# The last 96 gate and up columns of the routed experts repacked into 128-wide stationary tiles

## The edit

For the routed experts alone, the last 96 columns of gate and of up are laid out anew. The last 64 of gate and the last 64 of up form one stationary tile of 128 (six matmuls into the gate bank). The other 32 of gate and 32 of up form a tile whose left half is the high part and whose right half is the low part (four matmuls into the up bank: two full, two with the left half alone); its two halves are then added. So the last hidden tile takes 10 matmuls for 12, twice per expert. The order of the steps is changed so that both of these steps come last, as fifth and sixth. ScalarE and VectorE get more, narrower instructions in those two steps, the weights are split in three pieces for one, and the rows of the down weights are loaded in two parts to match. The shared expert stays as it was.

```diff
@@ -1655,7 +1656,13 @@
     def region(self, k):
 
         at, mid = 2 * self.cols * k, 2 * self.cols * k + 2 * self.gu_cols
-        return (self.split[:, at:mid].rearrange("p (l t g f) -> p l t g f", l=2, t=self.DT, g=2),
+        cut = at + 4 * self.DT * (self.F - self.rest + self.tail)
+        if k:
+            gu = (self.split[:, at:cut].rearrange("p (l t n) -> p l t n", l=2, t=self.DT),
+                  self.split[:, cut:mid].rearrange("p (t n) -> p t n", t=self.DT))
+        else:
+            gu = self.split[:, at:mid].rearrange("p (l t g f) -> p l t g f", l=2, t=self.DT, g=2)
+        return (gu,
                 self.split[:, mid:at + 2 * self.cols].rearrange("p (l t d) -> p l t d", l=2, t=self.FT))
 
     def region_flat(self, k):
...
+    def expert_pieces(self, n):
+
+
+        (rgu, rdn), (gu, dn) = self.views((n + 1) % 2), self.expert(n)
+        r, f = self.rest, self.FT - 1
+        whole, last = self.F - self.rest, self.F - self.tail
+        (main, narrow), n = gu, 2 * (self.rest - self.tail)
+        return [
+            (rgu[:, :, :, 0:whole],) + tuple(main[:, l, :, 0:2 * whole].rearrange("p t (g f) -> p t g f", g=2)
+                                             for l in range(2)),
+            (rgu[:, :, :, last:],) + tuple(main[:, l, :, 2 * whole:].rearrange("p t (g f) -> p t g f", g=2)
+                                           for l in range(2)),
+            (rgu[:, :, :, whole:last],) + tuple(narrow[:, :, n * l:n * (l + 1)].rearrange("p t (g f) -> p t g f", g=2)
+                                                for l in range(2)),
+            (rdn[:, 0:f], dn[:, 0, 0:f], dn[:, 1, 0:f]), (rdn[0:r, f], dn[0:r, 0, f], dn[0:r, 1, f])]
...
-    K = [FT * len(c) for c in COLS]
+    STEPS = [[(c, f) for c in cols for f in range(FT - 1)] + [(c, FT - 1) for c in cols] for cols in COLS]
+    K = [len(steps) for steps in STEPS]
...
@@ -1817,17 +1851,33 @@
                     pe.wait_ge(x_hi, XN[i + 1])
                     pe.wait_ge(x_lo, XN[i + 1])
                 for j in range(K[i]):
-                    c0, cw = COLS[i][j // FT]
-                    f = j % FT
+                    (c0, cw), f = STEPS[i][j]
                     q = GU[i] + j
                     need(pe, hf_ready, q - 1)
-                    for g, bank in ((0, GB), (1, UB)):
-                        m = 0
+                    gate, up = psum[GB + q % 2], psum[UB + q % 2]
+                    parts = [(dt, l, r) for dt in range(DT) for l, r in PARTS]
+                    x = [x_view(i, r)[:, :, c0:c0 + cw] for r in range(2)]
+                    if not is_expert(i):
+                        for g, bank in ((0, gate), (1, up)):
+                            for m, (dt, l, r) in enumerate(parts):
+                                last = mm(bank[0:FW[f], 0:cw], gu[:, l, dt, g, f * P:f * P + FW[f]], x[r][:, dt],
+                                          start=(m == 0), stop=(m == len(parts) - 1))
+                    elif f < FT - 1:
+                        for g, bank in ((0, gate), (1, up)):
+                            for m, (dt, l, r) in enumerate(parts):
+                                at = FULL * g + f * P
+                                last = mm(bank[:, 0:cw], gu[0][:, l, dt, at:at + P], x[r][:, dt], start=(m == 0),
+                                          stop=(m == len(parts) - 1))
+                    else:
+                        main, narrow = gu
+                        for m, (dt, l, r) in enumerate(parts):
+                            mm(gate[:, 0:cw], main[:, l, dt, 2 * FULL:], x[r][:, dt], start=(m == 0),
+                               stop=(m == len(parts) - 1))
+                        mm(up[:, 0:cw], narrow[:, 0], x[0][:, 0], start=True, stop=False)
                         for dt in range(DT):
-                            for l, r in PARTS:
-                                last = mm(psum[bank + q % 2][0:FW[f], 0:cw], gu[:, l, dt, g, f * P:f * P + FW[f]],
-                                          x_view(i, r)[:, dt, c0:c0 + cw], start=(m == 0), stop=(m == 3 * DT - 1))
-                                m += 1
+                            mm(up[0:H, 0:cw], narrow[:, dt, 0:H], x[1][:, dt], start=False, stop=False)
+                        for dt in range(1, DT):
+                            last = mm(up[:, 0:cw], narrow[:, dt], x[0][:, dt], start=False, stop=(dt == DT - 1))
                     last.then_inc(gu_ps, 1)
                     if is_expert(i) and is_expert(i + 1):
                         for k in TURN.get(j, ()):
...
                         need(act, hf_ready, q - 1)
-                        A_(sg[0:FW[f], q % 2, 0:cw], psum[GB + q % 2][0:FW[f], 0:cw], ACT.Silu).then_inc(sg_ready, 1)
+                        packed = is_expert(i) and f == FT - 1
+                        rows = H if packed else FW[f]
+                        if packed:
+                            A_(sg[H:, q % 2, 0:cw], psum[UB + q % 2][H:, 0:cw], ACT.Copy).then_inc(tail_low, 1)
+                        last = A_(sg[0:rows, q % 2, 0:cw], psum[GB + q % 2][0:rows, 0:cw], ACT.Silu)
+                        if packed:
+                            act.wait_ge(tail_sums, TS[i + 1] - K[i] + j + 1)
+                            narrow = sg[H:FW[f], q % 2, 0:cw]
+                            last = A_(narrow, narrow, ACT.Silu)
+                        last.then_inc(sg_ready, 1)
...
+                        packed = is_expert(i) and f == FT - 1
+                        if packed:
+                            dve.wait_ge(tail_low, TS[i + 1] - K[i] + j + 1)
+                            TT(sg[H:, q % 2, 0:cw], psum[UB + q % 2][0:H, 0:cw], sg[H:, q % 2, 0:cw],
+                               ALU.add).then_inc(tail_sums, 1)
                         dve.wait_ge(sg_ready, q + 1)
                         need(dve, hl_ready, q - 1)
-                        TT(hf[0:FW[f], q % 2, 0:cw], psum[UB + q % 2][0:FW[f], 0:cw], sg[0:FW[f], q % 2, 0:cw],
-                           ALU.mult).then_inc(hf_ready, 1)
+                        if not packed:
+                            TT(hf[0:FW[f], q % 2, 0:cw], psum[UB + q % 2][0:FW[f], 0:cw], sg[0:FW[f], q % 2, 0:cw],
+                               ALU.mult).then_inc(hf_ready, 1)
+                        else:
+                            TT(hf[0:H, q % 2, 0:cw], psum[GB + q % 2][H:, 0:cw], sg[0:H, q % 2, 0:cw], ALU.mult)
+                            TT(hf[H:FW[f], q % 2, 0:cw], sg[FW[f]:, q % 2, 0:cw], sg[H:FW[f], q % 2, 0:cw],
+                               ALU.mult).then_inc(hf_ready, 1)
```

More of the change, by code:

```diff
@@ L968, in _ @@
                         act.wait_ge(sw_loaded, 64)
-                        whole, high, low = shared_w.pieces(0, *shared_w.shared())[k]
+                        whole, high, low = shared_w.shared_pieces(0)[k]
                         A_(high, whole, ACT.Copy).then_inc(sw_high, 1)
@@ L1052, in shared_low @@
                 dve.wait_ge(sw_high, k + 1)
-                whole, high, low_ = shared_w.pieces(0, *shared_w.shared())[k]
+                whole, high, low_ = shared_w.shared_pieces(0)[k]
                 TT(low_, whole, high.bitcast(F32), ALU.subtract)
@@ L1645, in __init__ @@
         self.rest = F - (self.FT - 1) * P
+        self.tail = P // 2
         self.gu_cols = self.DT * 2 * F
@@ L1683, in load, with shared_pieces @@
         sp.dma_start(dn[:, 0:self.FT - 1], wd[0:full].rearrange("(t p) d -> p t d", p=P)).then_inc(done, 16)
-        sp.dma_start(dn[0:self.rest, self.FT - 1], wd[full:]).then_inc(done, 16)
-    def pieces(self, b, gu, dn):
-        rgu, rdn = self.views(b)
+        if n == self.E:
+            sp.dma_start(dn[0:self.rest, self.FT - 1], wd[full:]).then_inc(done, 16)
+            return
+        cut = self.F - self.tail
+        sp.dma_start(dn[0:self.tail, self.FT - 1], wd[cut:]).then_inc(done, 16)
+        sp.dma_start(dn[self.tail:self.rest, self.FT - 1], wd[full:cut]).then_inc(done, 16)
+    GU = 3
+    def shared_pieces(self, b):
+        (rgu, rdn), (gu, dn) = self.views(b), self.shared()
         r, f = self.rest, self.FT - 1
@@ L1731, in experts @@
     COLS = [[(0, CAP // 2), (CAP // 2, CAP // 2)] if is_expert(i) else [(0, NT[i] * P)] for i in range(NU)]
-    K = [FT * len(c) for c in COLS]
+    STEPS = [[(c, f) for c in cols for f in range(FT - 1)] + [(c, FT - 1) for c in cols] for cols in COLS]
+    K = [len(steps) for steps in STEPS]
     R = [(t + 1) // 2 for t in NT]
     NX = [XB if is_expert(i) else int(i > 0) for i in range(NU)]
+    H, FULL = weights.tail, F - weights.rest
+    SUMS = [len(COLS[i]) if is_expert(i) else 0 for i in range(NU)]
     def before(counts):
         return [sum(counts[:i]) for i in range(NU + 1)]
-    GU, DN, XN = before(K), before(R), before(NX)
+    TS, GU, DN, XN = before(SUMS), before(K), before(R), before(NX)
     XP = before([XB if is_expert(i) else 0 for i in range(NU)])
@@ L1763, in experts @@
         hh_ready, hl_ready = sem("hh_ready"), sem("hl_ready")
+        tail_low, tail_sums = sem("tail_low"), sem("tail_sums")
```

(19 more changed lines are left out.)

## The program it belongs to

```python
def _mlp(h, wg, wu, wd):
    return jax.nn.silu(h @ wg) * (h @ wu) @ wd
...
b, s, d = x.shape
N = b * s
NK = N * K                                  # K = 2
C = int(np.ceil(CAP_FACTOR * NK / E))       # 1.25, E = 16: C = 640 rows per expert
...
expert_outputs = jax.vmap(_mlp)(expert_inputs, w_gate, w_up, w_down)
...
return x + _mlp(x, sw_gate, sw_up, sw_down) + output_tokens.reshape(b, s, d)
```

## Baseline

| what | value |
| --- | --- |
| time, median of 3 (lowest to highest) | 893.25 us (891.38 to 895.49) |
| the profiled execution | 897.56 us, span 895.8 us |
| TensorE (PE) busy | 809.3 us, 90% of the span |
| VectorE (DVE) busy | 616.2 us, 69% |
| ScalarE (ACT) busy | 485.2 us, 54% |
| GpSimd (POOL) busy | 506.4 us, 57% |
| gate and up matmuls, line 1828 | 239.3 us busy, 1440 instructions |
| down-projection matmuls, line 1859 | 124.5 us busy, 1008 instructions |

### Profiler output for the unedited kernel

The page is one execution under the profiler, slowest core; times in us unless marked ns, Lnnn a source line. Parts: engine busy times, 40 slices in busy tenths (PEclk is TensorE's granted clock), DMA queues, the critical chain, the costliest instruction groups (busy, mean ns, idle before and its releaser), DMA issues. The chain is left out here.

```text
span 895.8 us, 19608 instructions
## 1 busy us (share of the span) xinstructions
PE 809.3 (90%) x7206; PEld 696.6 (78%) x7206; DVE 616.2 (69%) x1352; ACT 485.2 (54%) x1080; POOL 506.4 (57%) x650
## 2 busy tenths in 40 slices
PE   4265699999999999999898898999999999999998
PEld 3265577777777677777565778999999999999887
DVE  6999356688888989988754686665565565464276
ACT  5555222677676666666554233565665665665432
POOL 1999223425544547764456754367777777773700
PEclk9676798899999999999887699999999999999999
DMA  9333488676866565555302302266777667662582
GB/s 307 106 67 73 105 127 93 108 107 99 148 102 96 84 93 85 86 85 86 51 15 72 110 1 61 85 133 156 126 138 169 122 129 182 120 126 31 59 282 95
DMA packets 107527, 96.72 MB, mean 108 GB/s; under 512 B 30024, under 2 KB 104616, under 8 KB 107432
## 3 DMA queue, kind: packets, MB, share of 16 engines
q1 hardware_dynamic: 90584, 73.66, 39.2%
q0 software_dynamic: 15360, 21.15, 14.8%
q10 hardware_dynamic: 1488, 0.66, 0.4%
HBM read 40.99 MB, written 28.65 MB: 78 GB/s over the span
## 5 line engine op out<-in xcount | busy, mean ns | idle before, releaser
L1828 PE MATMUL bank<-xt,split 128*128 128x320 f32 (+4 forms) x1440 | 239.3, 324 | 3.8 <-DVE xt L1977 1.7
L1828 PEld LDWEIGHTS bank<-xt,split 128*128 128x128 f32 (+1 forms) x1440 | 217.6, 181 | 15.8 <-issue 4.8
L1025 DVE TENSOR_REDUCE mx<-bank 128x2 f32<-128x512 f32 x256 | 164.7, 686 | 44.3 <-PE bank L1210 43.8
L955 ACT ACTIVATE pr<-bank 128x512 f32<-128x512 f32 x256 | 139.7, 598 | 43.1 <-PE bank L1214 42.0
L2059 DVE TENSOR_TENSOR hf<-bank,sg 128x320 f32<-128x320 f32 (+5 forms) x123 | 63.6, 517 | 140.2 <-ACT sg L1951 138.2
L2115 POOL DMA_INDIRECT sum_scratch<-yb,sum_row x75 | 119.4, 1592 | 49.9 <-ACT yb L1930 31.9
L1951 ACT ACTIVATE sg<-bank 128x320 f32<-128x320 f32 (+5 forms) x123 | 56.7, 461 | 125.4 <-PE bank L1828 122.4
L1859 PE MATMUL bank<-split,hid 128*128 128x256 f32 (+1 forms) x1008 | 124.5, 283 | 0.0
L1859 PEld LDWEIGHTS bank<-split,hid 128*128 128x128 f32 (+1 forms) x1008 | 121.2, 189 | 0.5
L2106 POOL DMA_INDIRECT xg<-y_scratch,sum_row x80 | 86.2, 1077 | 54.7 <-issue 19.8
L1210 PE MATMUL bank<-split 48*128 48x256 f32 x512 | 101.2, 312 | 10.4 <-DVE mx L1025 6.0
(11 more groups left out here) (227 smaller groups left out, 1365.0 us busy)
## 6 DMA issues: line engine op xcount, KB each, us to landing
split<-raw SPq DMA_DIRECT2D x189, 128.0 KB, 4.8
raw<-in_L_ffn_w_gate_dram SPq DMA_DIRECT2D x16, 352.0 KB, 3.6
raw<-in_L_ffn_w_up_dram SPq DMA_DIRECT2D x16, 352.0 KB, 4.2
sum_scratch<-zero SPq DMA_DIRECT2D x1, 4736.0 KB, 17.6
y_scratch<-y SPq DMA_DIRECT2D x16, 256.0 KB, 3.0
raw<-in_L_ffn_w_down_dram SPq DMA_DIRECT2D x16, 256.0 KB, 4.8
h_scratch<-h_out SPq DMA_DIRECT2D x30, 128.0 KB, 2.7
out_dram<-h_tok SPq DMA_DIRECT2D x7, 512.0 KB, 4.1
```

What stands on the lines that cost most here:

```text
L955: A_(pr[:, 2 * (i % 4) + k].rearrange("p t s -> p (t s)"), psum[S2B + k], ACT.Exp, scale=SCALE).then_inc(p_ready, 1)
L1025: nc.vector.tensor_reduce(mx[:, :, 2 * j + k], psum[S1B + k].rearrange("p (t s) -> p t s", t=QT), AX.X, ALU.max).then_inc(s1_max, 1)
L1828: last = mm(psum[bank + q % 2][0:FW[f], 0:cw], gu[:, l, dt, g, f * P:f * P + FW[f]], x_view(i, r)[:, dt, c0:c0 + cw], start=(m == 0), stop ...
```

## Timing with the edit

Run time went up by 2.3%.

The changed kernel takes 914.3 us (median of 4 executions, 911.72 to 916.49), the kernel before 893.68 us (median of 4). The ratio is 1.0231, with a 95% interval of 1.0198 to 1.0265. TensorE has less to do and the kernel is slower.

The account below looks back on a forecast made before the run. TensorE was taken to bound the routed experts; 0.59 us saved against a 0.8 us wait costs fourteen experts 0.2 us each, first and last gain 0.59: about 2 us slower, plus extra pieces, 896 us, range 886 to 904.

Parts of the forecast that it names:

- What bounds the kernel and what is saved: Routed experts: TensorE bounds, 17.0 us each; four fewer products free 0.59 us per expert, 9.4 us in all.
- Which wait comes instead: Down-projection's third bank: TensorE waits for ScalarE's eviction, which program order puts after the packed steps' ping-pong, ending at 693.75.
- How long the wait is: Before the third down-projection bank: TensorE waits about 0.8 us against 0.59 saved, giving 17.2 us per expert.
- How many experts pay: Fourteen experts with expert neighbours pay 0.2 us each; the first and the last keep their 0.59.
- The sum: Whole kernel: about 2 us slower, a little more for extra pieces; 896 us, range 886 to 904.

## Looking back

### Why the prediction was wrong

**The main cause.** The change takes 0.59 us of matmuls out of each routed expert and puts a ping-pong into it twice: a sum on VectorE, a narrow activation on ScalarE, two products on VectorE. In ScalarE's program the eviction of the down-projection's first bank stands behind that ping-pong. TensorE stands idle for 1.35 us until that bank is free for the last nine of its 45 down-projection matmuls, and an expert takes 18.0 us for 17.0. With the eviction and the last row copy and subtraction moved forward, and all the new work kept, an expert took 16.4 us and the kernel 889.4 us against 895.5 before. With the 68 matmuls but without the copy, the sum, the second activation and the second product of each packed step it took 883.5 us. With two low-part matmuls of each of these steps repeated, so that an expert has 72 again, it stayed at 913.2. With the two packed steps third and sixth in place of fifth and sixth TensorE waited for the product of the third step instead, and it took 910.9.

**What bounds the kernel and what is saved.** The prediction said that TensorE sets the pace in the experts and that four matmuls are 0.59 us of each, 9.4 us in all, if nothing else ends later. Right: without the new elementwise work an expert fell from 17.0 to 16.3 us, and the expert stretch by 9.5.

**Which wait comes instead.** It said that the eviction behind the ping-pong would come too late for the third group of down-projection matmuls. Right in place: that is the wait in the trace, and it went when the eviction was moved together with the row copy and subtraction.

**How long the wait is.** It forecast 0.8 us and 17.2 us per expert; measured were 1.35 and 18.0. This term was mis-sized, by two things. First, it let VectorE start an instruction every 0.40 us, the spacing of plain ones. The start of the first sum it had right (10.6 us behind the expert's start); from there to the end of the eviction it counted 5.55 us, and 6.07 were measured. The instructions of the packed steps started 0.51 us apart, and four such starts lie in that piece, 0.44 us; the other 0.1 is spread over the handoffs. With all VectorE operands of these steps moved to partition 0 (the sum and the narrow product are then not used), which takes out a fifth such start too, that of the first sum, the spacing was 0.40 again, an expert took 17.46 us and the kernel 902.7. The page "VectorE: DVE Perf Modes" of the Trainium skill, section "Two Vector instructions with no wait between them", says that "A held instruction starts only when every earlier Vector instruction has finished", and that an instruction is held when an input or its output starts in another group of 32 partitions than that of the last instruction that read, or wrote, the same memory; the trace agrees, 0.51 us apart where the start partitions change, against 0.40. Second, the nine matmuls after a wait were counted at their running pace, 1.07 us (9 of 45 in 5.34 us), and took 1.32.

**How many experts pay.** It said that fourteen experts lose 0.2 us and that the first and the last keep their gain. This step failed outright, for the first and for the last. The distance from the first to the second expert covers a down-projection of only 18 matmuls, so TensorE waited 3.69 us for the last row subtraction behind the ping-pong, where it waited 0.25 before. After that wait the granted clock was 0.50 and the next 48 matmuls took 9.7 us, for 7.3 before. The first two experts together cost 6.5 us more than before: 3.4 by that wait, 2.5 by the slower matmuls, and 1.6 by the wait of 1.35 us in the second with its slower nine, less 1.2 saved. The clock's part is not a sure price: with the four matmuls put back TensorE waited 3.08 us at the same place, the clock stayed at 1.00, and the 48 took 7.28. With the eviction moved forward the first two experts still cost 4.2 us more (37.0 us from the first expert's start to the third's, 555.68 to 592.65, for 32.8), after a wait of 2.71 us and with 48 matmuls in 10.06; that is most of what separates 889.4 from 883.5 us. The last expert lost 0.35 us in place of gaining 0.59, with a wait of 0.39 us in the down-projection behind its steps.

**The sum.** It put 2 us of loss against 20.6 measured. Of those, 13.1 lie in the thirteen steady distances, where the forecast's 0.2 us each make 2.6; 6.5 lie in the first two experts and 0.35 in the last. The forecast of 896 us and its range up to 904 missed because a balance of 0.8 against 0.59 us was nearly even: an error of 0.8 us per expert was four times the net loss of 0.2 that it left.

### What to carry to other kernels

A step cut from the engine that sets the pace can be worth nothing when the instructions that pay for it stand, in another engine's program, ahead of what frees the first engine's buffers; move that release ahead of them first, then count the gain. A ping-pong between two engines is priced by its length from end to end, once in the steady state and once at the stage's edges, where the work that hides it is shorter. A wait there can cost twice, in itself and in the clock behind it: here the clock was at 0.50 behind three of five such waits of 2 to 3.7 us, and at 1.00 behind the other two.

### What the runs showed of the hardware

- VectorE's instructions of 320 columns in the expert steps took 0.47 to 0.50 us each. Plain ones, with all operands from partition 0, started about 0.40 us apart; those whose operands started at another partition than those of the one before started 0.51 us apart, and so did the plain one behind them. With all moved to partition 0 the same number of instructions started 0.39 to 0.41 us apart.
- ScalarE showed something like it: in the changed kernel the copy from partition 64 up and the activation from partition 0 behind it, 0.43 us each, started 0.46 us apart (692.71 and 693.17 us into the span), where a plain activation and the weight copy behind it started 0.34 apart (685.09 and 685.43). No run took this apart from other causes.
- Nine matmuls that followed a wait for a bank took 1.31 to 1.35 us in three kernels, against 1.07 in a stream.
- The granted clock behind TensorE's wait ahead of the second expert did not go by the wait's length, with one profiled execution of each kernel. After 3.69 us without matmuls it was 0.50 over the next 5 us, and 48 matmuls took 9.73 us; after 2.71 us (eviction moved forward) 0.50 and 10.06 us; after 2.98 us (operands from partition 0) 0.50 for 2 us, then 0.73, and 8.67 us; after 3.08 us (four matmuls put back) 1.00 and 7.28 us; after 2.06 us (packed steps third and sixth) 1.00.
